# Small experts' second layer with results laid out by group, and unrolled loops over the large experts

## The diff under test

In `groups_inner` the four matmuls that stand next to each other in the instruction stream now go to the same 32 output partitions, where they went to four different ones. In `groups_results` the second layer's matmul has 32 input partitions instead of 128 zero-padded ones, four neighbours use four different ranges of partitions and four banks, the bias is transposed once and added when banks are emptied (three by VectorE, one by ScalarE in four pieces), six banks form a ring, and the turn reads contiguous rows. ScalarE copies the turned tiles. Each W2 load is issued as four. In `experts` the loop over experts is unrolled, weights are split four chunks ahead instead of five, and the first four tiles of rows are fetched by one indirect DMA each and transposed on TensorE.

```diff
--- before.py
+++ after.py
         @block.sync
         def _(sp):
-            sp.dma_start(b1_n[:], a["L0_ffn_b1"].rearrange("(a q) f -> a (q f)", q=4)).then_inc(s_b, 16)
+            for j in range(SETS):
+                sp.dma_start(b1_n[4 * j:4 * j + 4, :].rearrange("a (q f) -> a q f", q=4),
+                             a["L0_ffn_b1"][NPS * j:NPS * (j + 1), :].rearrange("(q a) f -> a q f", q=4)).then_inc(s_b, 16)
...
             mm = nc.tensor.matmul
-            pe.wait_ge(s_b, 16)
+            pe.wait_ge(s_b, 16 * SETS)
...
                     for e in range(NPS):
-                        r = slice(F * (e % 4), F * (e % 4) + F)
-                        last = mm(p_a[r, j, e // 4 * N:(e // 4 + 1) * N], w[:, j % WB, e, :], rows[:, NPS * j + e, :],
+                        r = slice(F * (e // 4), F * (e // 4) + F)
+                        last = mm(p_a[r, j, e % 4 * N:(e % 4 + 1) * N], w[:, j % WB, e, :], rows[:, NPS * j + e, :],
                                   start=True, stop=True)
                     last.then_inc(s_w1, 1)
...
 def groups_results(nc, k, a):
+    QUAD, WAYS, RING = 4, 4, 6
-        rows = sb("rows", [P, ES, N])
-        w = sb("w", [P, WB, NPS, F])
-        w2_t = sb("w2_t", [P, 2, 4, QPS, P])
-        res, b2 = sb("res", [ES, 2, GPT, P]), sb("b2", [ES, D])
+        rows = sb("rows", [P, N, ES])
+        w = sb("w", [P, WB, QUAD, WAYS, F])
+        w2_t = sb("w2_t", [P, 2, QUAD, P])
+        res, b2, b2_t = sb("res", [ES, 2, GPT, P]), sb("b2", [ES, D]), sb("b2_t", [P, DC, ES])
         p_a = ps("p_a", [P, 2, 512])
-        p_w = ps("p_w", [P, 4, 512])
+        p_w = ps("p_w", [P, RING, 512])
...
+        def bank(n, q):
+            return (WAYS * n + q) % RING
+        def bank_before(n, q):
+            m = WAYS * n + q - RING
+            return m // WAYS, m % WAYS
+        def combined_bank(c, t):
+            return bank(SETS * (c + 1) + 1, t % 2)
+        def by_neighbours(c, j, q):
+            n = SETS * c + j
+            e = NPS * j + QUAD * q
+            return rows[:, :, e:e + QUAD], p_w[:, bank(n, q), :].rearrange("p (n a) -> p n a", a=QUAD), e
         @block.sync
...
+            for n in range(SETS * DC):
+                c, j = n // SETS, n % SETS
+                if n >= WB:
+                    sp.wait_ge(s_wt, n - WB + 1)
+                for x in range(QUAD):
+                    sp.dma_start(w[:, j % WB, x], a["L0_ffn_W2"][NPS * j + x:NPS * (j + 1):QUAD, c * P:(c + 1) * P, :]
+                                 .rearrange("q p f -> p q f")).then_inc(s_w[j % WB], 16)
...
+            def weights(n):
+                act.wait_ge(s_wt, n + 1)
+                if n >= 2:
+                    act.wait_ge(s_w2, n - 1)
+                nc.scalar.activation(w2_t[:, n % 2].rearrange("p a d -> p (a d)"), p_a[:, n % 2, :], ACT.Copy).then_inc(s_wte, 1)
+            act.wait_ge(s_bt, 1)
+            nc.scalar.activation(b2_t[:].rearrange("p c e -> p (c e)"), p_a[:, 1, :], ACT.Copy).then_inc(s_b2, 1)
+            act.wait_ge(s_b2, 1)
+            weights(0)
+            for c in range(DC):
...
+                    if j + 1 < SETS:
+                        weights(n + 1)
+                    act.wait_ge(s_w2, n + 1)
+                    if c and j == 0:
+                        act.wait_ge(s_rt, NT * c)
+                    to, src, e = by_neighbours(c, j, 1)
+                    for x in range(QUAD):
+                        last = nc.scalar.activation(to[:, :, x], src[:, :, x], ACT.Identity, scale=1.0, bias=b2_t[:, c, e + x:e + x + 1])
+                    last.then_inc(s_w2e[1], 1)
+                for t in range(NT):
+                    m = NT * c + t
+                    act.wait_ge(s_rt, m + 1)
+                    if m >= 2:
+                        act.wait_ge(s_o, m - 1)
+                    nc.scalar.activation(res[:, t % 2].rearrange("e g d -> e (g d)"), p_a[:, t % 2, :], ACT.Copy).then_inc(s_rte, 1)
+                if c + 1 < DC:
+                    weights(SETS * (c + 1))
...
+            v.wait_ge(s_b2, 1)
+            for c in range(DC):
...
+                    v.wait_ge(s_w2, n + 1)
+                    if c and j == 0:
+                        v.wait_ge(s_rt, NT * c)
+                    for q in (0, 2, 3):
+                        to, src, e = by_neighbours(c, j, q)
+                        nc.vector.tensor_tensor(to, src, b2_t[:, c, e:e + QUAD].unsqueeze(1).broadcast_to([P, N, QUAD]),
+                                                ALU.add).then_inc(s_w2e[q], 1)
...
+                    xt = k.x[:, t, c * P:(c + 1) * P]
+                    nc.vector.scalar_tensor_tensor(xt, p_w[:, combined_bank(c, t), 0:P], k.gate[:, 2:3], xt,
+                                                   ALU.mult, ALU.add).then_inc(s_res, 1)
...
+            def weights(n):
+                j = n % SETS
+                pe.wait_ge(s_w[j % WB], 16 * QUAD * (n // WB + 1))
+                if n >= 2:
+                    pe.wait_ge(s_wte, n - 1)
+                for x in range(QUAD):
+                    last = nc.tensor.transpose(p_a[:, n % 2, x * P:(x + 1) * P], w[:, j % WB, x].rearrange("p q f -> p (q f)"), k.ident[:])
+                last.then_inc(s_wt, 1)
+            def second(n):
+                c, j = n // SETS, n % SETS
+                pe.wait_ge(s_wte, n + 1)
+                for q in range(WAYS):
+                    before, way = bank_before(n, q)
+                    if before >= 0:
+                        pe.wait_ge(s_w2e[way], before + 1)
+                if c and j == 1:
+                    pe.wait_ge(s_res, NT * c)
+                for x in range(QUAD):
+                    for q in range(WAYS):
+                        r = slice(F * q, F * q + F)
+                        last = mm(p_w[:, bank(n, q), :].rearrange("p (n a) -> p n a", a=QUAD)[:, :, x], w2_t[r, n % 2, x, :],
+                                  k.inner[r, QUAD * j + x, :], start=True, stop=True)
+                last.then_inc(s_w2, 1)
+            def turn(c, t):
+                m = NT * c + t
+                if t >= 2:
+                    pe.wait_ge(s_rte, m - 1)
+                else:
+                    pe.wait_ge(s_wte, SETS * (c + 1))
+                for g in range(GPT):
+                    last = nc.tensor.transpose(p_a[:, t % 2, g * P:(g + 1) * P], rows[:, group_at(t, g), :], k.ident[:])
+                last.then_inc(s_rt, 1)
+            def combined(c, t):
+                m = NT * c + t
+                pe.wait_ge(s_rte, m + 1)
+                if t >= 2:
+                    pe.wait_ge(s_res, m - 1)
+                for g in range(GPT):
+                    last = mm(p_w[GRP * g:GRP * (g + 1), combined_bank(c, t), 0:P], k.pick_t[:, P * t + GRP * g:P * t + GRP * (g + 1)],
+                              res[:, t % 2, g, :], start=True, stop=True)
+                last.then_inc(s_o, 1)
...
+            pe.wait_ge(s_b, 16)
+            for c in range(DC):
+                last = nc.tensor.transpose(p_a[:, 1, c * P:(c + 1) * P], b2[:, c * P:(c + 1) * P], k.ident[:])
+            last.then_inc(s_bt, 1)
+            weights(0)
+            pe.wait_ge(s_b2, 1)
+            for c in range(DC):
                 for j in range(SETS):
                     if j + 1 < SETS:
+                        if c and j == 0:
+                            pe.wait_ge(s_rte, NT * c)
+                        weights(SETS * c + j + 1)
+                    second(SETS * c + j)
+                for q in range(WAYS):
+                    pe.wait_ge(s_w2e[q], SETS * (c + 1))
+                turn(c, 0)
                 for t in range(NT):
                     if t + 1 < NT:
+                        turn(c, t + 1)
+                    elif c + 1 < DC:
+                        pe.wait_ge(s_rte, NT * c + NT - 1)
+                        weights(SETS * (c + 1))
+                    combined(c, t)
...
-    AHEAD = 5
+    AHEAD = 4
     LOOK = 2
     TURN = 5
-    SPLIT_NEXT = (2, 4, 9, 11, 13)
+    SPLIT_NEXT = (2, 4, 9, 11)
     BIAS_AT = 4
+    START = BLOCKS[0][1]
...
         def split_at(blk, c, last):
-            if blk == 0 and 0 <= c and c + AHEAD < HC:
-                return c + AHEAD
+            if blk == 0 and 1 <= c <= HC - AHEAD:
+                return c + AHEAD - 1
             if blk == LAST and c in SPLIT_NEXT and not last:
                 return HC + SPLIT_NEXT.index(c)
             return None
         def each_expert(eng, body):
-            with eng.Fori(0, E - 1) as e:
-                body(e, False)
-            body(E - 1, True)
+            for e in range(E):
+                body(e, e == E - 1)
...
+            for n in range(START):
+                g.indirect_dma_start(y[:, n, :], None, k.normed_rows,
+                                     bass.IndirectOffsetOnAxis(ap=k.slots[:, n:n + 1], axis=0)).then_inc(s_start[n], 16)
             nc.gpsimd.tensor_copy(index[:], k.parts[:, 0]).then_inc(s_idx, 1)
             g.wait_ge(s_idx, 1)
-            gather(0)
-            gather(1)
```

(92 more changed lines are left out.)

## The program it belongs to

```python
# 128 small experts (32 x 4), hidden width 32; tokens in 128 groups of 32,
# each expert takes one token of each group
inner = jax.nn.relu(jnp.einsum('bnesd,esdf->bnesf', permuted, W1) + b1)
result_permuted = jnp.einsum('bnesf,esdf->bnesd', inner, W2) + b2
result = jnp.einsum('bnesd,bntes->bntd', result_permuted, perm)
x = x + jnp.tanh(g_ffn[0]) * result
...
# 8 large experts, hidden width 2048, two experts per token, 1280 slots per expert
disp = buf[:E * C].reshape(E, C, D)
h = jax.nn.silu(jnp.einsum('ecd,ehd->ech', disp, fc1_w) + fc1_b[:, None, :])
y = jnp.einsum('ech,ehd->ecd', h, fc2_w) + fc2_b[:, None, :]
```

## The kernel as it stood

| | |
|---|---|
| median of three runs | 3262.64 us |
| profiled execution | 3264.88 us, its span 3263.2 us |
| PE busy | 2869.9 us (88%) |
| DVE busy | 1731.9 us (53%) |
| ACT busy | 807.2 us (25%) |
| mean granted TensorE clock | 0.934 |
| small experts, first layer, matmul stretch of chunk 1 of 4 (eight sets) | 547.4 to 558.7 us |
| small experts, second layer, sets of the first chunk | 619.7 to 656.5 us |
| second layer, one tile of tokens, start to start | 1.14 us |
| second layer, last bank copy of the last chunk | starts at 869.5 us |
| large experts, first issue to last phase | about 1285 to 3165 us |

### Profiler output for the unedited kernel

One profiled execution on the slowest core, in us unless ns is written; L12 is line 12 of the kernel. 1 busy time (PEld: TensorE's weight loads), 2 busy tenths in 40 slices (PEclk: granted clock), 3 DMA queues, 4 the chain that ended last, 5 costly groups with the idle time before them and its releaser, 6 DMA issues. The chain is left out here.

```text
span 3263.2 us, 47956 instructions
## 1 busy us (share of the span) xinstructions
PE 2869.9 (88%) x16968; PEld 2391.3 (73%) x16968; DVE 1731.9 (53%) x3196; ACT 807.2 (25%) x1418; POOL 734.5 (23%) x854
## 2 busy tenths in 40 slices
PE   6999866799989973899999999999999999999920
PEld 5777745788856642788798898897897888988920
DVE  4555478556646657635535545445346355355239
ACT  2333223533312220312212212222122122122100
POOL 1111010000013213223223232232222231322125
PEclk9999998899987977899999999999999999999965
DMA  4000004421011161312413223223223123232045
GB/s 159 2 3 3 1 4 67 77 32 26 13 48 45 49 231 34 103 36 51 99 26 77 73 45 77 63 44 93 43 49 101 23 62 87 36 81 53 16 136 189
DMA packets 288158, 200.54 MB, mean 61 GB/s; under 512 B 154624, under 2 KB 222064, under 8 KB 287984
## 3 DMA queue, kind: packets, MB, share of 16 engines
q1 hardware_dynamic: 260592, 145.92, 15.9%
q0 software_dynamic: 21760, 41.97, 7.6%
q10 hardware_dynamic: 5632, 10.28, 0.9%
HBM read 143.04 MB, written 55.05 MB: 61 GB/s over the span
## 5 line engine op out<-in xcount | busy, mean ns | idle before, releaser
L1753 PE MATMUL e_p_h<-e_rows_h,e_w_h 128*128 128x384 f32 (+1 forms) x1536 | 546.0, 355 | 27.3 <-DVE e_rows_l L1667 27.3
L1677 DVE CAST e_hid_h<-e_hid 128x384 fp32r<-128x384 f32 (+1 forms) x384 | 148.6, 387 | 764.7 <-PE e_p_y L1772 568.1
L1755 PE MATMUL e_p_h<-e_rows_h,e_w_l 128*128 128x384 f32 (+1 forms) x1536 | 545.6, 355 | 0.0
L1754 PE MATMUL e_p_h<-e_rows_l,e_w_h 128*128 128x384 f32 (+1 forms) x1536 | 544.4, 354 | 0.0
L1770 PE MATMUL e_p_y<-e_w_h,e_hid_h 128*128 128x512 f32 x1280 | 502.6, 393 | 22.6 <-DVE e_hid_l L1679 22.4
L1772 PE MATMUL e_p_y<-e_w_h,e_hid_l 128*128 128x512 f32 x1280 | 505.7, 395 | 0.0
L1771 PE MATMUL e_p_y<-e_w_l,e_hid_h 128*128 128x512 f32 x1280 | 504.8, 394 | 0.0
L1556 POOL DMA_INDIRECT e_got<-normed_rows,e_index x320 | 322.7, 1008 | 89.4 <-issue 83.6
L1753 PEld LDWEIGHTS e_p_h<-e_rows_h,e_w_h 128*128 128x128 f32 x1536 | 289.5, 189 | 59.8 <-issue 28.0
L1551 POOL TENSOR_TENSOR e_pool_gap<-ones 128x1 f32<-128x1 f32 x184 | 49.3, 270 | 1235.3 <-DVE e_y L1695 828.0
L1754 PEld LDWEIGHTS e_p_h<-e_rows_l,e_w_h 128*128 128x128 f32 x1536 | 289.3, 188 | 31.2
(11 more groups left out here) (293 smaller groups left out, 4013.0 us busy)
## 6 DMA issues: line engine op xcount, KB each, us to landing
e_w_raw<-in_L_ffn_fc_w SPq DMA_DIRECT2D x512, 64.0 KB, 2.0
e_w_raw<-in_L_ffn_fc_w SPq DMA_DIRECT2D x128, 256.0 KB
x_resident<-in_x SPq DMA_DIRECT2D x8, 1024.0 KB
f_w<-in_L_ffn_W SPq DMA_DIRECT2D x32, 256.0 KB, 4.2
s_w<-in_L_ffn_W SPq DMA_DIRECT2D x32, 256.0 KB, 3.8
x_rows<-x_resident SPq DMA_DIRECT2D x8, 1024.0 KB, 4.3
normed_rows<-r_xn SPq DMA_DIRECT2D x8, 1024.0 KB, 4.5
sum_rows<-r_xn SPq DMA_DIRECT2D x8, 1024.0 KB, 6.6
```

Source lines behind the costliest of these rows:

```text
L1677: nc.vector.tensor_copy(hid_h[:, bank, 0:w], hid[:, 0:w]).then_inc(s_hh, 1)
L1753: mm(o, hi, rows_h[:, b, cols], start=b == 0, stop=False)
L1754: mm(o, hi, rows_l[:, b, cols], start=False, stop=False)
L1755: last = mm(o, lo, rows_h[:, b, cols], start=False, stop=b == DC - 1)
```

## Forecast, written ahead of the run

TensorE was taken to set the pace almost everywhere the change acts. Second layer -52, first layer +56 and large experts -22 us gave about -18 us: 3245 us, range 3200 to 3290.

## Timing with the edit

Run time went down by 2.5%.

The changed kernel takes 3182.03 us, the median of four runs (3173.75 to 3189.85), against 3263.74 us before (3260.35 to 3267.94): a ratio of 0.9749 with a 95% interval from 0.9716 to 0.9782.

The account below looks back on a forecast made before the run.

Parts of the forecast that it names:

- Second layer: Small experts' second layer: matmuls at 44 ns a record instead of 117, plus a faster turn; 50 to 55 us gained.
- A set of 16 experts: Second layer: a set falls from 4.01 us to about 3 us, saving 30 us over 32 sets.
- The tiles in which the results are turned back: Second layer's turn: weight loads fall from 246 to 146 ns, saving about 0.25 us a tile, 30 us over 128 tiles.
- First layer: Small experts' first layer: neighbours on the same output partitions run one after another, 107 to 117 ns each; 50 to 65 us lost.
- Start of the large experts: Before the large experts' first block: transposing rows on TensorE removes some 12 to 15 us of its 27.3 us idle time.
- Loop ends over the large experts: Large experts: unrolling takes away seven loop ends, 1 to 1.5 us each.

## Review

### Why the prediction was wrong

The direction was right, the size was not: 18 us were forecast and 81.7 us measured, 3263.74 to 3182.03 us. The main cause of the measured outcome is the small experts' second layer, 53.1 us of the 75.0 us between the two spans, where four neighbouring matmuls now use different input partitions and overlap. Then come the large experts' loop and start, 43.1 us, against a loss of 20.3 us in the small experts' first layer. Two terms were mis-sized, and some 56 us of the miss of 63.7 us are theirs: the loss in the first layer was put at 56 us and was 20.3, and the large experts' loop was put at 7 to 10.5 us and gave 29.2 with the new order of weight splits.

**Second layer, forecast -52 us: -53.1 us, right in sum.** The reasoning was that a matmul with 32 input partitions, with neighbours on different partitions, runs at the gather's 44 ns a record instead of 117 ns. It does: 45.8 us for 1024 records. With the order of those matmuls changed so that neighbours share their partitions, the kernel takes 3285.8 us, 103.8 us more. About half of that is the lost overlap (2.82 us for the 32 records of a set in place of 1.17, both at the full clock), the rest is that the clock then fell to half; so without the overlap the gain of the sets is gone.

The parts were off in opposite ways. A set of 16 experts was put at 3 us and takes 2.63 us at the full clock, limited by the emptying of banks (TensorE waits 0.87 us for VectorE in each), so the four stretches of sets fell from 126.5 to 85.5 us (summed from the first to the last matmul of each stretch), 41 us instead of 30. The tiles in which the results are turned back were to give 30 us and gave 16 (147.3 to 131.5 us). Their weight loads fell from 246 to 150 ns as read, and a tile from 1.14 to 0.94 us; but the first two to four tiles of each chunk take 1.63 us, since there the clock is granted at half (0.57 of full in the 8 us at the start of one turn). The rest of the stretch grew by some 4 us; in it TensorE waits 2.20 us for the last banks before each turn, where it waited 0.98 us. The change also wrote out the loop over this layer's four chunks. From the last matmul of one chunk to the first set of the next it was 2.0 us and is 0.8 us, at three borders, so at most some 4 us of the gain are the loop's; no run separates them, nor the contiguous rows of the turn.

**First layer, forecast +56 us (50 to 65): +20.3 us. This step failed.** That four neighbours on the same 32 output partitions no longer overlap was right. With the order of the matmuls interleaved and nothing else touched, the layer takes 110.4 us instead of 132.5, and the kernel 3156.4 us. What failed is the price, 107 to 117 ns a record, or 27 us a chunk where the stretch took 11.3. It was taken from the second layer's matmuls (3.74 us for 32 records), whose weights are 128 columns wide. Here they are 32 columns wide, and three of the four chunks take 15.5 us, the other 17.1. TensorE's timeline of after, last chunk:

```profile
620.73 15.50 PE L730 MATMUL f_p_a<-f_rows,f_w 128*32 128x128 f32 x256 [1.62 <-DVE f_rows L689]
```

(15.50 less the 0.27 us of the last one) / 255 is 60 ns a record; the same working gives the second layer's 32 records 112 ns, so the price used was nearly twice too high. The profile of before had the difference in it: a weight load of 128 x 32 has a mean of 122 ns there (L728) and one of 128 x 128 has 194 ns (L827). A row should be taken as a price only for the same shape, in weights as well as in rows. That the width makes the difference is read from these rows; no run changes the width alone. The Trainium skill ("TensorE: Matmul & The Clock Gate", section "LDWEIGHTS (loading the stationary operand)") says that the time of a weight load goes by its columns and not by the height of the contraction; the trace agrees for the loads of these matmuls, with medians of 187 ns for 32 x 128, 192 ns for 128 x 128 and 110 ns for 128 x 32. The loads of the transposes, also 128 x 128, took 141 ns from contiguous rows and 253 ns from the strided rows of the kernel before, so the columns are not all that counts. TensorE's waits for W1, 7.4 us before, vanished as the matmuls grew longer; they were part of the 11.3 us already and explain none of the miss.

**Start of the large experts, forecast -12 to -15 us: -13.9 us, right in size.** Rows transposed on TensorE no longer take turns with the weights on VectorE, and TensorE's single wait of 27.3 us became 4.0 us there, with 4.7 us more for the rows' own loads. No run makes this part of the change alone; it is read from the two traces.

**Loop ends over the large experts, forecast as seven of 1 to 1.5 us, 7 to 10.5 us in all: -29.2 us in this stretch. This step failed too.** The 1 to 1.5 us came from no row of the trace. Unrolling alone, in the kernel before, gives 24.7 us (3237.03 against 3261.7 us), 23.9 of them between the first and last layer 1 matmul; rolling up again in the changed kernel costs 26.7 us there. And the ends that cost are six, not seven: VectorE issues nothing for 2.9 to 3.4 us at each of the six borders where the loop jumps back, in both rolled kernels; at the seventh, where the loop is left, and in the unrolled kernels the next instruction follows at once. So a jump back costs 4.0 to 4.5 us in all (23.9 / 6 and 26.7 / 6).

The idle time sits on VectorE, but it is at the head of a chain: in the kernel before, the hidden rows are split late and TensorE waits for them. The profile's waits showed this as TensorE waiting 22.4 us for the low half of the hidden rows, in 15 places, and I did not follow these to where they stood: six of them, 2.2 to 2.6 us each, stand right behind the six jumps. With the loop rolled up again in the changed kernel, TensorE waits mainly for the low half of the weights instead, 19.3 us against 4.9 us. The loops of all engines are rolled or unrolled together in these runs, so this chain is read from the traces and not tested engine by engine.

With the weights split five chunks ahead again, and all loops unrolled, this stretch is 6.5 us longer, so my explanation after the result, that the weight chunk transposed in an expert's first step was the cause, was also wrong. It rested on a releaser: at one border the trace put VectorE's idle 3.2 us down to TensorE's last matmul, at the next one to nothing ("issue"). The Trainium skill ("Runtime: NRT & Kernel Launch", section "Instruction fetch mechanics") says that a taken branch whose target is outside the window of instructions at hand makes the engine fetch them by DMA before it goes on. VectorE's gap fits that, and so does its absence where the loop is left; no run here shows the fetch itself, and that it is the fetch stays argued.

The median fell by 6.7 us more than the profiled spans did, as the profiled run of after was the slowest of four that spread over 16.1 us. The two slower ones had a mean granted clock of 0.929, the two faster ones 0.934 and 0.935; why it differs is open.

### What to carry to other kernels

Write small matmuls so that neighbours in the instruction stream differ in their input or output partitions; the order alone was worth 22 us in one layer, and about 100 us in the other, where half of it was a lower granted clock. Before a row is used as the price of a new matmul, compare the width of its weights and not only its rows. A loop with a long body can cost a silence behind each jump back, here about 3 us on VectorE and 4.0 to 4.5 us on the whole. It shows as idle time "issue", or under a releaser that had long been done. Comparing the last border, where the loop is left, with the others shows it in a single trace.

### What the runs showed of the hardware

The granted clock fell to half in parts of the new second layer. Stretches of after, with busy times of PE, PEld, DVE, ACT and POOL, and the granted clock before the DMA share:

```profile
636.00:645.00 9.00, 2.63 (x12) 1.63 (x10) 0.69 (x1) 1.82 (x3) 0.00 (x0) 0.72 0.54 97
645.00:676.00 31.00, 24.91 (x289) 20.47 (x289) 15.09 (x24) 13.13 (x39) 0.00 (x0) 0.50 0.53 84
...
681.00:706.00 25.00, 25.00 (x322) 15.31 (x322) 9.26 (x27) 15.56 (x27) 0.00 (x0) 1.00 0.01 1
...
728.00:736.00 8.00, 5.80 (x53) 3.71 (x47) 2.59 (x5) 3.28 (x8) 0.00 (x0) 0.57 0.08 13
736.00:760.00 24.00, 24.00 (x308) 14.82 (x304) 9.08 (x26) 15.29 (x26) 0.00 (x0) 1.00 0.01 2
```

TensorE was busy for 2.6 of the 9 us ahead of the second layer, waiting for the bias and W2, and the whole first chunk then ran at half clock (1.2 GHz): its sets take 3.54 us each (656.46 less 652.93 us in the timeline) in place of 2.63, 7.3 us for eight. Each later turn begins at half clock too. The first chunk is not the same in every execution: with the same second layer, in the kernel whose first layer was interleaved, its eight sets took 20.6 us in place of 26.5, at a granted clock of 0.89. In the kernel with the second layer's neighbours on the same partitions the clock was at half in a stretch where TensorE was busy for 28.56 of 31 us. What made it fall there no run shows.
